# PSUM banks by the length of the score tile, woven input transposes, values' weights first, and a last down product in halves

**Profile.** The page is one execution under the profiler, slowest core; times in us unless marked ns, Lnnn a source line. Parts: engine busy times, 40 slices in busy tenths (PEclk is TensorE's granted clock), DMA queues, the critical chain, the costliest instruction groups (busy, mean ns, idle before and its releaser), DMA issues.

```text
span 2243.4 us, 34134 instructions; the slowest of 8 cores (2202.6 to 2243.4 us)
## 1 busy us (share of the span) xinstructions
PE 2159.8 (96%) x13680; PEld 1268.1 (57%) x13680; DVE 786.3 (35%) x1048; ACT 663.4 (30%) x947; POOL 78.8 (4%) x104
## 2 busy tenths in 40 slices
PE   3899999999999999999999999999999999999997
PEld 2666666666555565565466456556546645655653
DVE  4355555555565222222321322222232132222222
ACT  3455455555342431132023023113202302311310
POOL 1000000000232000000000000000000000000000
PEclk9999999999999999999999999999999999999999
DMA  8496333112333430010011011001001101100103
GB/s 227 78 243 115 58 57 58 34 25 39 127 132 113 188 113 15 29 57 29 15 45 56 1 43 57 15 29 57 29 15 45 55 1 43 57 15 29 57 20 151
DMA packets 21169, 144.02 MB, mean 64 GB/s; under 512 B 2832, under 2 KB 2960, under 8 KB 11152
## 3 DMA queue, kind: packets, MB, share of 16 engines
q1 hardware_dynamic: 14976, 96.48, 12.2%
q0 software_dynamic: 5312, 45.09, 9.7%
q10 hardware_dynamic: 720, 0.19, 0.0%
HBM read 156.43 MB, written 27.26 MB: 82 GB/s over the span
## 4 chain that ended last, share of the span: by engine, by line
PE 94%; DVE 2%; DMA 1%; ACT 1%; issue 1%; POOL 0%; ACTq 0%; DVEq 0%; SPq 0%; POOLq 0%
PE HALF L740 44%; PE HALF L791 22%; PE PJ L662 11%; PE PJ L645 5%; PE PJ L627 3%; PE SC L627 3%; PE OP L694 1%; PE TP L583 1%; PE SC L680 1%; PE SC L662 1%; DVE QH_f L855 1%; PE HALF L729 1%; DMA YT_f<-x_full 1%; DMA BQKV<-f_blob 1%; PE TP L571 0%
## 5 line engine op out<-in xcount | busy, mean ns | idle before, releaser
L740 PE MATMUL HALF<-YF_f,GD_f 128*128 128x384 bf16 x3024 | 501.7, 326 | 0.0
L740 PE MATMUL HALF<-YF_f,UD_f 128*128 128x384 bf16 x3024 | 501.7, 326 | 0.0
L791 PE MATMUL HALF<-DDG_f,HBUF_f 128*128 128x512 bf16 x2304 | 498.6, 379 | 0.0
L740 PEld LDWEIGHTS HALF<-YF_f,GD_f 128*128 128x128 bf16 x3024 | 295.9, 98 | 196.2
L740 PEld LDWEIGHTS HALF<-YF_f,UD_f 128*128 128x128 bf16 x3024 | 295.9, 98 | 195.5
L791 PEld LDWEIGHTS HALF<-DDG_f,HBUF_f 128*128 128x128 bf16 x2304 | 225.4, 98 | 271.0
L924 DVE SCALAR_TENSOR_TENSOR HBUF_f<-HALF,USC,SIG_f 128x1152 bf16<-128x1152 f32 x64 | 90.7, 1417 | 761.7 <-PE HALF L740 748.7
L1033 ACT ACTIVATE SIG_f<-HALF,GSC 128x1152 f32<-128x1152 f32 x64 | 78.1, 1220 | 805.1 <-PE HALF L740 805.1
L934 DVE TENSOR_TENSOR YS_f<-YS_f,HALF 128x2048 f32<-128x2048 f32 x72 | 164.7, 2287 | 339.5 <-PE HALF L791 339.5
L662 PE MATMUL PJ<-XHF_f,W_f 128*128 128x384 bf16 x1392 | 247.4, 327 | 19.6 <-DVE QH_f L855 9.9
L1029 ACT ACTIVATE UD_f<-GUD_f 128x2048 bf16<-128x2048 uint8 x63 | 120.4, 1911 | 298.4 <-PE HALF L740 297.5
(11 more groups left out here) (59 smaller groups left out, 980.6 us busy)
## 6 DMA issues: line engine op xcount, KB each, us to landing
GUD_f<-u_blob SPq DMA_DIRECT2D x64, 768.0 KB, 4.3
W_f<-f_blob POOLq DMA_DIRECT2D x24, 1024.0 KB, 8.3
XT_f<-x_full SPq DMA_DIRECT2D x9, 1024.0 KB, 10.1
YT_f<-x_full SPq DMA_DIRECT2D x9, 1024.0 KB, 4.8
y_res<-YT_f SPq DMA_DIRECT2D x9, 1024.0 KB, 3.8
YS_f<-y_res SPq DMA_DIRECT2D x9, 1024.0 KB, 7.1
out<-YS_f POOLq DMA_DIRECT2D x9, 1024.0 KB, 4.2
wo_bf<-f_blob POOLq DMA_DIRECT2D x1, 8192.0 KB, 50.6
```

The lines of the kernel that those rows point to most:

```text
L740: mm = e.matmul(half[:, piece * 512:piece * 512 + R.qn], weights_of[:, c * 128:(c + 1) * 128], B.YF[:, c * R.tq + piece * R.qn: c * R.tq + ...
L791: mm = e.matmul(half[:, d * 512:(d + 1) * 512], B.HBUF[:, c2 * R.tq + j * 128: c2 * R.tq + (j + 1) * 128], B.DDG[:, c2 * 2048 + d * 512: c ...
```

**Starting point.**

| what | value |
|---|---|
| time, median of 3 runs | 2242.68 us (2241.08 to 2244.96) |
| profiled execution: own time / span | 2244.91 us / 2243.4 us |
| spans of the even cores (0, 2, 4, 6) | 2243.4, 2239.4, 2239.1, 2240.1 us |
| spans of the odd cores (1, 3, 5, 7) | 2202.6, 2204.3, 2203.9, 2210.1 us |
| core 0: TensorE busy | 2159.8 us, 96% of the span |
| core 0: VectorE / ScalarE busy | 786.3 us (35%) / 663.4 us (30%) |
| chain that ended last, by engine | PE 94%, DVE 2%, DMA 1%, ACT 1%, issue 1% |

**Task.**

```python
def layer(x, Wqkv, bqkv, Wo, bo, gate, up, down):      # x: (4, 2048, 2048) f32
    kqv = layernorm(x) @ Wqkv + bqkv                    # 16 heads of 128
    q, k, v = kqv.reshape(b, s, 3, 16, 128)[...]
    scores = einsum('bsnh,btnh->bnst', k, q) / sqrt(128)
    scores = triu(scores) - 10000 * tril(ones, -1)
    attn = softmax(scores, axis=2)
    x = x + einsum('bnkq,bknh->bqnh', attn, v).reshape(b, s, 2048) @ Wo + bo
    y = layernorm(x)
    g, u = y @ gate.T, y @ up.T                         # 8192 wide, weights dequantized:
    return x + (silu(g) * u) @ down.T                   # (uint8 - 128) * scale of the row
```

**Change tried.** Four things are changed. Each plan gets a number `short`: while a tile's index is below it (even cores: 4, odd cores: 0), even cores keep scores in banks 0 to 2 and let units alternate between banks 7 and 3; for longer tiles scores have banks 0 to 3 and units bank 7, as before. In the start phase the transposes of tile k+1 are woven into the first unit of step k, in place of standing ahead of the units of their own step, and the start tables are laid out anew. The weights of the first pair are loaded values first, then keys, then queries (before: keys, queries, values on even cores, and keys, values, queries on odd ones). The last down product, its sum and its store are made in two halves of 1024 columns.

```diff
@@ class Plan @@
-            if pos + need > self.sc_banks[n >= self.ni - self.per]:
+            if pos + need > self.sc_banks[self.stage(n) - 1]:
...
+    def stage(self, n):
+        if n >= self.ni - self.per:
+            return 3 + (n >= self.ni)
+        return 1 if self.items[n][1] < self.short else 2
...
-                put(u, 1 + (n >= self.ni - self.per) + (n >= self.ni))
+                put(u, self.stage(n))
@@ FIRST = Plan( @@
-    q0=0, nq=9, nk=9, qn=384, kn=384, sc_banks=(4, 3),
-    pj_banks=((7, 3, 0, 1, 2), (7,), (7, 3), (7, 3)),
-    start={2: [("k", 0, 0), ("k", 1, 0)], 3: [("q", 0, 0), ("q", 1, 0)],
-           4: [("v", 0, 0)], 5: [("v", 1, 0), ("k", 0, 1), ("k", 1, 1)],
-           6: [("q", 0, 1), ("q", 1, 1)], 7: [("v", 2, 0)]},
-    late=("q2", "k2", "v3", "v4"), w_order=(1, 0, 2), o_first=5,
+    q0=0, nq=9, nk=9, qn=384, kn=384, short=4, sc_banks=(3, 4, 3),
+    pj_banks=((7, 3, 0, 1, 2), (7, 3), (7,), (7, 3), (7, 3)),
+    start={1: [("v", 0, 0)], 2: [("k", 0, 0)], 3: [("k", 1, 0), ("v", 1, 0)],
+           4: [("q", 0, 0)], 5: [("q", 1, 0), ("k", 0, 1)],
+           6: [("k", 1, 1), ("v", 2, 0)], 7: [("q", 0, 1)], 8: [("q", 1, 1)]},
+    late=("q2", "k2", "v3", "v4"), w_order=(2, 1, 0), o_first=5,
@@ LAST = Plan( @@
-    q0=9, nq=7, nk=16, qn=448, kn=512, sc_banks=(4, 4),
-    pj_banks=((7, 0, 1, 2, 3), (7,), (7,), (7, 3, 2)),
-    start={3: [("k", 0, 0), ("k", 1, 0)], 4: [("v", 0, 0)], 5: [("v", 1, 0)],
...
-    late=("q1", "k3", "v7"), w_order=(1, 2, 0), o_first=6,
+    q0=9, nq=7, nk=16, qn=448, kn=512, short=0, sc_banks=(4, 4, 4),
+    pj_banks=((7, 0, 1, 2, 3), (7,), (7,), (7,), (7, 3, 2)),
+    start={2: [("v", 0, 0)], 4: [("v", 1, 0)], 5: [("k", 0, 0)],
...
+    late=("q1", "k3", "v7"), w_order=(2, 1, 0), o_first=6,
@@ build_nc @@
+    def last_halves(R, g, j):
+        if g == IGR - 1 and j == R.nq - 1:
+            return slice(0, 1024), slice(1024, 2048)
+        return (slice(0, 2048),)
@@ gpsimd_engine @@
-            e.wait_ge(dn_ev, R.nq * (IGR - 1) + j + 1)
-            e.dma_start(out=out_hbm[j * 128:(j + 1) * 128, :],
-                        in_=B.YS[j][:, :]).then_inc(d_out, 16)
+            for i, cols in enumerate(last_halves(R, IGR - 1, j)):
+                e.wait_ge(dn_ev, R.nq * (IGR - 1) + j + 1 + i)
+                e.dma_start(out=out_hbm[j * 128:(j + 1) * 128, cols],
+                            in_=B.YS[j][:, cols]).then_inc(d_out, 16)
@@ tensor_engine @@
+        for i in range(4):
+            x_group(0, i)
         for k in range(R.nk):
-            for i in range(4):
-                x_group(k, i)
+            x_groups = [(x_group, k + 1, i) for i in range(4)] \
+                if k + 1 < R.nk else []
             for u in R.start_units(k):
-                unit(u, [])
+                unit(u, x_groups)
+                x_groups = []
+            for f, x, y in x_groups:
+                f(x, y)
...
+                for cols in last_halves(R, g, j):
+                    for c2 in range(IGR):
...
+                        for d in range(cols.start, cols.stop, 512):
+                            mm = e.matmul(
+                                half[:, d:d + 512],
...
+                    mm.then_inc(dn_mm, 1)
@@ vector_engine @@
+                for i, cols in enumerate(last_halves(R, g, j)):
+                    e.wait_ge(dn_mm, R.nq * g + j + 1 + i)
+                    e.tensor_tensor(B.YS[j][:, cols], B.YS[j][:, cols],
+                                    gate_set(g + j)[:, cols], ALU.add
+                                    ).then_inc(dn_ev, 1)
```

More of the change, by code:

```diff
@@ L101, with __init__ @@
 class Plan:
-    def __init__(self, q0, nq, nk, qn, kn, sc_banks, pj_banks, start, late,
-                 w_order, o_first, at):
+    def __init__(self, q0, nq, nk, qn, kn, short, sc_banks, pj_banks, start,
+                 late, w_order, o_first, at):
         self.q0, self.nq, self.nk, self.qn, self.kn = q0, nq, nk, qn, kn
-        self.sc_banks, self.pj_banks = sc_banks, pj_banks
+        self.short, self.sc_banks, self.pj_banks = short, sc_banks, pj_banks
         self.start, self.late = start, late
@@ L187, in count @@
         user = {}
-        stage_units = [0, 0, 0, 0]
+        stage_units = [0, 0, 0, 0, 0]
         def free(banks):
@@ L550, in gpsimd_engine @@
         for j in range(R.nq):
-            e.wait_ge(dn_ev, R.nq * (IGR - 1) + j + 1)
-            e.dma_start(out=out_hbm[j * 128:(j + 1) * 128, :],
-                        in_=B.YS[j][:, :]).then_inc(d_out, 16)
-        e.wait_ge(d_out, 16 * R.nq)
+            for i, cols in enumerate(last_halves(R, IGR - 1, j)):
+                e.wait_ge(dn_ev, R.nq * (IGR - 1) + j + 1 + i)
+                e.dma_start(out=out_hbm[j * 128:(j + 1) * 128, cols],
+                            in_=B.YS[j][:, cols]).then_inc(d_out, 16)
+        e.wait_ge(d_out, 16 * (R.nq + 1))
     def tensor_engine(e, R):
@@ L785, in tensor_engine @@
                     e.wait_ge(dn_ev, R.nq * g + j - 1)
[L786 to L797, removed]
+                for cols in last_halves(R, g, j):
+                    for c2 in range(IGR):
+                        if j == 0 and c2 == IGR - 1:
+                            e.wait_ge(h_ok, IGR * (g + 1))
+                            e.wait_ge(dd_ok, IGR * (g + 1))
+                        for d in range(cols.start, cols.stop, 512):
+                            mm = e.matmul(
+                                half[:, d:d + 512],
+                                B.HBUF[:, c2 * R.tq + j * 128:
+                                       c2 * R.tq + (j + 1) * 128],
+                                B.DDG[:, c2 * 2048 + d:c2 * 2048 + d + 512],
+                                start=(c2 == 0), stop=(c2 == IGR - 1))
+                    mm.then_inc(dn_mm, 1)
     def vector_engine(e, R):
```

**Effect.** Run time went down by 1.4%.

The changed kernel takes 2213 us beside 2243.8 us of the kernel before (medians, the latter of four runs): the ratio is 0.9863, with a 95% interval of 0.9839 to 0.9886, so it is 1.1 to 1.6% faster.

What follows compares the result with a forecast made beforehand. On the slowest, even cores TensorE is busy 96% of the span, so only its idle time, first-data wait and tail can be saved. Terms -14 - 1.5 + 2 - 3 - 2 = -18.5 us give 2224 us, range 2214 to 2235.

Steps and rivals of the forecast that it cites:

- 14 us back from the stops: Attention, units beside one-bank score tiles: a second bank removes most waits for a bank's eviction; some 14 us gained.
- 1.5 more from the first pair of heads: Attention, first pair of heads: the second bank for units gives back about 1.5 us more.
- 2 lost where scores land in bank 3 behind a unit: Attention, before a longer tile: scores can land in bank 3 just after a unit; about 0.5 us every other pair, 2 lost.
- 17.0 us of listed waits: Attention, 125 to 620 us: 43 waits of about 0.4 us, all for a bank's eviction.
- The start: Start phase: woven transposes hide 0.60 us copy waits, values first begins projection about 3 us earlier; net gain 3 us.
- The end: Last down product: halves cut the last sum's second part to about 1.15 us and move half in its store; 2 us gained.
- strongest way to the other side: Attention's short slots: softmax chain paces them, waits reappear, and the start stalls at each tile; 2248 us, slower given 0.04.

**Why the direction was right and the gain too small.**

**The cause.** Even cores are the slowest, and beside score tiles of one bank TensorE stopped at nearly every projection unit, because the unit's one PSUM bank was still being emptied. A second bank for these units alone took the kernel to 2216.3 us (ratio 0.9883), which is some 26 of the whole change's 30.8 us. From core 4 before to core 4 after, where neither waits for the residual (below), the span fell by 28.5 us: 24.6 in attention (618.25 to 593.60 us), 3.4 at the start and 0.4 at the end. The forecast was 18.5 us in all, with 2214 to 2235 us as its range.

**The term that failed: 14 us back from the stops, 1.5 more from the first pair of heads, 2 lost where scores land in bank 3 behind a unit; 13.5 us in all.** It came to 24.6 us on core 0: 4.8 in the first pair of heads (pair 0) and 19.8 in the next six. The step that failed was to price a stop at its listed idle time alone. In the trace with the banks alone pairs 1 to 6 had 14.0 us less of listed idle, in 36 stops (waits for evictions fell from 18.4 us in 49 to 4.4 us in 13, of which 2.3 us in 3 are new waits of scores), where the forecast had 14 less 2. But these pairs got shorter by 19.7 us. The difference is (19.7 - 14.0) / 36 = 0.16 us a stop. Its size fits the overlap of matmuls: a unit of 16 takes 2.76 us and one of its matmuls is listed with 0.326 us, so they start (2.76 - 0.326) / 15 = 0.162 us apart, and 0.164 us of each matmul's listed time lies under the next one. After a stop nothing lies over it, so a stop costs its idle time and some 0.16 us more. A slot is the work on one head and one tile of queries, 18 to a pair of heads. Slot by slot the price fits too: listed idle of 0.65, 0.54, 0.49 and 0.45 us in slots 3 to 6, and slots shorter by 0.81, 0.70, 0.65 and 0.61 us. With the second bank taken away again from two of four tile indices the slots beside those tiles returned to their old length (the first of them in every other pair), and the kernel took 2227.3 us.

The Trainium skill has a figure of this size in "TensorE: Matmul & The Clock Gate", section "Single matmul latency": at 2.4 GHz one matmul takes (398 + columns) / 2.4 ns, thus some 166 ns more than its columns. This trace lists the same, 0.326 us for 384 columns at a granted clock of 1.00, but the profile models the ends of matmuls, and with them what it lists as idle; measured are the lengths of the slots, taken from starts alone.

**The other two parts of that term.** The first pair alone gave 5.1 us with the banks alone, not 1.5: the stops that went were of 0.7 to 0.9 us each but one, 4.1 us in 6, with 0.16 us more for each. The loss to bank 3 was foreseen in kind: three waits of scores, 2.3 us in all. But it was no loss on balance, since the same units then had no stop of their own: slots 7 and 8 together went from 7.316 to 7.159 us in the mean of six pairs. The 17.0 us of listed waits that the forecast started from also left out 1.7 us of the same waits, in 7 stops.

**Not in the sum: the residual.** In the kernel before, core 0's third output product waited 2.62 us, because its bank could not be emptied before the residual (the rows of x to be added) had landed. It then took 5.17 us, against 3.62 us in the changed kernel. Timeline of the kernel before:

```profile
593.05 5.17 PE L627 MATMUL PJ<-WO_f,OS_f 128*128 128x512 bf16 x16 [2.62 <-DVE YT_f L834]
```

Right after that wait the granted clock was 0.50, which is 1.2 GHz (the column before the last two, 593 to 596 us):

```profile
593.00:596.00 3.00, 2.95 (x8) 1.05 (x9) 2.77 (x5) 0.00 (x0) 3.00 (x1) 0.50 0.00 0
```

The changed kernel, the same product:

```profile
561.42 3.62 PE L643 MATMUL PJ<-WO_f,OS_f 128*128 128x512 bf16 x16
```

That slot lost 4.35 us, which is the rest of the 28.94 us that attention gained on core 0. The load of these rows took 12.0 to 14.9 us on the even cores before, and 11.2 to 11.6 with the change. Before, by each core's own clock, core 0's ran (572 to 587 us) while core 1 loaded weights (571.0 to 580.7 and 576.0 to 587.1); after the change it had landed at 554.9 us, before core 1's next load at 556.6. With the second bank at two indices only the loads met again on all four pairs of cores (556 to 572 us) and took 12.2 to 14.1. That the two loads get in each other's way is a reading of these traces that stays open: no run changed that alone, the cores' clocks are not aligned, and in the kernel before core 4's load met core 5's just as fully and took 12.0 us. Such waits may be why the time of the kernel before scatters by 5 us (2241.1 to 2246.6), as one even core or another waits.

**The start: 3 us forecast, 1.9 to 4.3 us measured** over the four even cores (first scores); with the start alone changed the kernel took 2241 us, ratio 0.9982. The reasons held: projection began 3.1 us earlier, with values; the waits on copies fell from 4.8 us in 9 to 0.8 us in 2 (not every one had been of 0.60 us: the first three were of 0.40); and steps of one unit got a wait for the next tile of 1.46 us. Not foreseen was a wait for weights on cores 2 and 4, of 1.4 and 1.8 us. In the time itself the gain of the start alone is not clear of noise (0.9960 to 1.0005).

**The end: 2 us forecast, 0.2 to 0.4 us measured.** The sum and the store gave the 2.1 us: the last store landed 5.2 us after the last matmul, not 7.3. (The 9 us of span that the forecast put behind the start of the last sum lie behind its end; behind its start there are 11.3.) What failed was to let the gain pass to the end of the program: GpSimd's branch over the other program then waited 2.5 us and not 0.4 for its next instruction, with a fetch of 8 KB of code in that time. With the halves alone the kernel was as slow as before (ratio 1.0005), while on the odd cores, which end without that branch, the span behind the last matmul fell from 10.6 to 8.0 us. The Trainium skill has a rule that bears on this in "Runtime: NRT & Kernel Launch", section "Instruction fetch mechanics": a taken branch to code outside the pages at hand forces a fetch before execution can go on. These traces fit that: a fetch falls between branch and next instruction where the wait is 2.5 us, and none where it is 0.41. That this fetch is the cause is a reading of the times, and why none fell there before stays open.

**The forecast's strongest way to the other side** (the softmax chain on VectorE and ScalarE paces the slots beside short score tiles) did not come: in slots 2 to 6 of each pair the units now follow each other without a listed wait.

**What to carry to other kernels.**

Count the stops of a matmul stream and not only its idle time: each of them cost 0.16 us here beyond what the profile lists as idle, some 40% more on stops of 0.39 us in the mean. A wait of a unit for its own bank shows where there is too little other work between two units; a second bank is needed only there, and the scores can keep it elsewhere. When work is cut at the very end of a program, look behind the last transfer too: what follows it, here a branch, can take the gain back.

**What the runs showed of the hardware.**

- A stopped stream of matmuls lost 0.16 us beyond its listed idle ahead of units of 384 columns (slots 2 to 4) and the same ahead of units of 256 (slots 5 and 6): the extra cost of a stop did not depend on the unit's width. The overlap of listed times is as even: 0.164 us at 384 columns, and 0.163 at 256 (a unit of 32 listed with 3.65 us, one matmul with 0.272, thus 0.109 apart).
- After a wait of 2.62 us TensorE's granted clock was 0.50 (1.2 GHz) from 593 to 596 us, and the product of 16 matmuls that began there took 5.17 us in place of 3.62.
- A branch over code cost GpSimd 0.41 us in the kernel before, with the banks alone and with the start alone, and 2.5 to 2.8 us in the three kernels whose last store is in halves.
- One load of 1 MB, the first rows of the residual, took from 11.1 to 15.6 us to land on the four even cores of one execution (the last product in halves alone).
